# A decoder layer on one core: cross attention by chunks of queries, with self attention as side work between its steps

**Profile.** One profiled execution on the slowest core, in us unless ns is written; L12 is line 12 of the kernel. 1 busy time (PEld: TensorE's weight loads), 2 busy tenths in 40 slices (PEclk: granted clock), 3 DMA queues, 4 the chain that ended last, 5 costly groups with the idle time before them and its releaser, 6 DMA issues. The chain is left out here.

```text
span 917.0 us, 13802 instructions
## 1 busy us (share of the span) xinstructions
PE 819.6 (89%) x4844; PEld 396.8 (43%) x4845; DVE 292.4 (32%) x786; ACT 557.9 (61%) x793; POOL 119.4 (13%) x99
## 2 busy tenths in 40 slices
PE   2898999999899999999999999997999649999995
PEld 1453644444321111111111111112567539999995
DVE  5845345747431000000000000001144663333332
ACT  1686322222589999999999999996222113333332
POOL 0236450000030000000000000000000022333332
PEclk9998999999999999999999999998899669999998
DMA  9000050110107705900000000000921321111110
GB/s 250 13 0 1 0 171 9 57 37 21 54 4 134 89 1 217 231 2 1 1 1 1 1 1 1 1 1 2 320 82 57 110 75 35 48 51 55 55 47 21
DMA packets 31164, 51.73 MB, mean 56 GB/s; under 512 B 3596, under 2 KB 23184, under 8 KB 30992
## 3 DMA queue, kind: packets, MB, share of 16 engines
q1 hardware_dynamic: 24768, 35.37, 14.4%
q0 software_dynamic: 3664, 12.23, 4.4%
q10 hardware_dynamic: 2688, 3.51, 1.4%
HBM read 37.33 MB, written 14.42 MB: 56 GB/s over the span
## 5 line engine op out<-in xcount | busy, mean ns | idle before, releaser
L1097 ACT ACTIVATE pbuf<-psum 128x1024 f32<-128x1024 f32 x384 | 357.6, 1081 | 4.9 <-PE psum L716 4.3
L716 PE MATMUL psum<-pbuf,vbuf 128*17 128x512 f32 x1536 | 202.1, 598 | 7.1 <-DVE arena L1386 3.1
L703 PE MATMUL psum<-arena 64*128 64x512 f16 (+1 forms) x624 | 114.8, 387 | 16.5 <-ACT duo L1097 4.0
L1175 ACT ACTIVATE pbuf<-psum,duo 128x128 f32<-128x128 f32 x176 | 47.9, 383 | 102.3 <-PE psum L913 102.3
L703 PEld LDWEIGHTS psum<-arena 64*128 64x128 f16 (+1 forms) x624 | 29.3, 94 | 184.4 <-ACT pbuf L1097 162.2
L575 PE MATMUL psum<-arena 128*128 (+2 forms) x384 | 92.3, 392 | 8.1 <-POOL arena L416 7.4
L1019 ACT ACTIVATE pbuf<-psum 128x1024 f32<-128x1024 f32 x32 | 32.8, 1024 | 92.8 <-PE psum L575 92.7
L913 PEld LDWEIGHTS psum<-vbuf,duo 128*128 128x128 f32 x704 | 83.1, 194 | 1.0
L913 PE MATMUL psum<-vbuf,duo 128*128 128x128 f32 x704 | 83.3, 277 | 0.0
L1386 DVE COPY arena<-psum 128x512 f32<-128x512 f32 x12 | 8.3, 692 | 218.2 <-PE psum L716 218.2
L923 PE MATMUL psum<-arena,pbuf 128*128 x336 | 76.0, 379 | 0.0
(11 more groups left out here) (224 smaller groups left out, 798.9 us busy)
## 6 DMA issues: line engine op xcount, KB each, us to landing
w1e<-in_w SPq DMA_DIRECT2D x2, 4096.0 KB, 21.9
arena<-in_w SPq DMA_DIRECT2D x8, 1024.0 KB, 11.5
arena<-q_parts SPq DMA_DIRECT2D x24, 128.0 KB, 14.3
arena<-k_parts SPq DMA_DIRECT2D x24, 100.1 KB, 14.0
res<-in_x SPq DMA_DIRECT2D x4, 512.0 KB, 15.1
q_parts<-w1e SPq DMA_DIRECT2D x8, 256.0 KB, 2.4
q_whole<-arena SPq DMA_DIRECT2D x4, 512.0 KB, 3.4
x_rows<-pbuf SPq DMA_DIRECT2D x4, 512.0 KB, 3.0
```

The costliest lines, as they stand in the source:

```text
L703: mm = pe.matmul(bank(2 * (i % 3) + e, QC, n), kst[g][half, hf, t * P:t * P + n], qst[g][half, hf, qc * QC:qc * QC + QC], start=True, stop ...
L716: mm = pe.matmul(psum[32 * h:32 * h + VW, 6, :], vx[0:n, t, hh * VW:(hh + 1) * VW], p_slot(2 * t + h // 2)[0:n, (h % 2) * QC:(h % 2) * QC ...
L1097: act.activation(p_slot(i)[0:n, :], psum[0:n, pair:pair + 2, :].rearrange("p b n -> p (b n)"), ACT.Exp, scale=SCORE).then_inc(c_exp, 1)
L1175: ins = act.activation(hT[j][:, f, :], psum[:, 2 * j + f // 4, (f % 4) * P:(f % 4) * P + P], ACT.Gelu, bias=b1b[j][:, f:f + 1])
```

**Old kernel.**

| | before |
|---|---|
| median of three runs | 916.69 us (914.70 to 916.71) |
| the profiled execution's own time | 919.14 us |
| its span | 917.0 us |
| mean granted TensorE clock | 0.966 of full speed |
| TensorE busy (matmuls) | 819.6 us, 89% |
| ScalarE busy | 557.9 us, 61% |
| VectorE busy | 292.4 us, 32% |
| TensorE and ScalarE busy, 160 to 200 us (self stage) | 40.0 and 10.8 of 40 us |
| TensorE and ScalarE busy, 400 to 500 us (cross stage) | 92.6 and 100.0 of 100 us |

**Task.**

```python
def _L0_attn_ref(x, ...):                       # self attention
    theta_q = (x @ Wq.T + bq) / wavelengths + phase_bias      # theta_k likewise
    sim = cos(theta_q) @ cos(theta_k).T + sin(theta_q) @ sin(theta_k).T
    return softmax(sim / sqrt(128)) @ V @ Wo.T + bo

def _L0_xattn_ref(x, y, ...):                   # cross attention, 16 heads
    attn = softmax(q @ k.T / sqrt(16))          # q from x (2048 rows), k and v from y (1601 rows)
    return relu((attn @ v) @ W1 + b1) @ W2 + b2

x = x + _L0_attn_ref(_layernorm(x), ...)
x = x + _L0_xattn_ref(_layernorm(x), ctx_768, ...)
x = x + _L0_ffn_ref(_layernorm(x), ...)         # each token through its best one of 8 experts
```

**Patch.** The cross stage is turned round: it now goes by chunks of queries and, within a chunk, by groups of heads, 208 steps in one straight sequence. All keys are stacked in SBUF at its start; the stacked queries of a chunk are loaded chunk by chunk. So cross steps of chunk 0 can begin once unit 0 is finished. A schedule (`work_order`) puts unit 1, with the tail of unit 0 in it, then two of the eight pairs of unit 2 and part of the tail of unit 1 ahead of the first cross step. The other 14 pairs of units 2 and 3, and the tails, are side items that follow the second score group of a cross step: two half pairs of scores ("ss", 512 columns each) at steps k and k+2 and the values ("sv") at step k+5. The PSUM banks are dealt anew: two pairs for cross scores in place of three, two single banks for side items, and one for each of the two value accumulators. The exps of cross steps have six buffers of their own in SBUF. The first half of the experts' first weights is loaded when the last self unit is done, the other half after the cross stage; both were loaded in the cross stage before.

```diff
+def work_order():
+    scores = lambda s, i: [("ss", s, 2 * i), ("ss", s, 2 * i + 1)]
+    tail = lambda s: ([("den", s, 0)], [("wo", s, 0), ("wo", s, 1)], [("turn", s, 0), ("turn", s, 1)], [("q", s, 0), ("q", s, 1)])
+    lead, parts = [], dict(zip((0, 2, 4, 5), tail(0)))
+    for i in range(S_PAIRS):
+        lead += scores(1, i) + [("sv", 1, i - 1) if i else ("sv", 0, S_PAIRS - 1)] + parts.get(i, [])
+    lead += scores(2, 0) + [("sv", 1, S_PAIRS - 1), ("den", 1, 0)] + scores(2, 1) + [("sv", 2, 0), ("wo", 1, 0), ("wo", 1, 1), ("sv", 2, 1)]
+    steps = [[] for _ in range(STEPS + 2)]
+    for k, part in zip((2, 4), tail(1)[2:]):
+        steps[k] += part
+    for s, at in ((2, (60, 68, 72, 74)), (3, (120, 123, 127, 129))):
+        for k, part in zip(at, tail(s)):
+            steps[k] += part
+    for j in range(2, 2 * S_PAIRS):
+        s, i = 2 + j // S_PAIRS, j % S_PAIRS
+        k = 2 + 15 * j // 2 if s == 3 else 6 + 9 * (j - 2)
+        for back, item in zip((0, 2, 5), scores(s, i) + [("sv", s, i)]):
+            steps[k + back].append(item)
+    for u in range(NQ * NG - 1):
+        steps[MT * (u + 1) + 4].append(("ct", u, 0))
+    number, n = {}, 0
+    for items in [lead] + steps:
+        for item in items:
+            if item[0] in JOBS:
+                number[item] = n
+                n += 1
+    number[("ct", NQ * NG - 1, 0)] = n
+    return lead, steps, number
...
+        kst = arena[:, 0:4 * MP].bitcast(F16).rearrange("p (h m) -> p h m", h=2 * NG)
+        P0 = 4 * MP
+        p_x = [arena[:, P0 + 1024 * i:P0 + 1024 * i + 1024] for i in range(6)]
...
-        qst = [stack(w1e[:, 8324:8324 + T])] + [stack(arena[:, c:c + T]) for c in (4096, 0, 6144)]
-        kst = [stack(w1e[:, 6720 + 2:6720 + 2 + MP])] + [stack(arena[:, c:c + MP]) for c in (11396, 8192, 12998)]
...
+        SIDE, O_CROSS, O_SELF = 4, 6, 7
...
+            sp.wait_ge(k_stored, 48)
+            sp.wait_ge(v_evac, MT)
+            for later, (h0, h1) in enumerate(((0, HP), (HP, 2 * NG))):
                 for r in range(4):
                     for e in range(2):
-                        q_stack(0, r, e, u * QC, QC, st_q0)
-            for g in range(1, NG):
-                if g == 1:
-                    sp.wait_ge(q_mm, 2 * NQ)
-                    sp.wait_ge(q_split, NQ)
+                        sp.dma_start(kst[rows_of(r, e), h0:h1, 0:M], heads(k_parts, r, e, h0, h1)).then_inc(st_k[later], 16)
+            for c in range(NQ):
+                chunk = slice(c * QC, c * QC + QC)
+                sp.wait_ge(q_split, c + 1)
+                for j in range(2):
+                    sp.dma_start(q_parts[j, :, chunk].rearrange("(c p) t -> p c t", c=KD), q_hl[:, j]).then_inc(q_stored, 16)
+                sp.dma_start(q_whole[:, chunk].rearrange("(c p) t -> p c t", c=KD), qf).then_inc(q_stored, 16)
+                sp.wait_ge(q_stored, 48 * (c + 2))
+                if c >= 2:
+                    sp.wait_ge(c_mm, 2 * MT * NG * (c - 1))
                 for r in range(4):
                     for e in range(2):
-                        k_stack(sp, g, r, e).then_inc(st_ld[g], 16)
-                        q_stack(g, r, e, 0, T, st_ld[g])
-                if g == 2:
-                    sp.wait_ge(c_mm, 2 * MT * NQ)
-                    sp.wait_ge(c_tr, NQ)
-                    for k in range(KD):
-                        sp.dma_start(w1v[:, k, :].rearrange("p (e f) -> p e f", e=E),
-                                     a["w1"][:, k * P:k * P + P, :].rearrange("e p f -> p e f")).then_inc(ld_w1e, 16)
+                        sp.dma_start(qst[c % 2][rows_of(r, e)], heads(q_parts, r, e, 0, 2 * NG)[:, :, chunk]).then_inc(st_q[c], 16)
+            def w1(k):
+                sp.dma_start(w1v[:, k, :].rearrange("p (e f) -> p e f", e=E),
+                             a["w1"][:, k * P:k * P + P, :].rearrange("e p f -> p e f")).then_inc(ld_w1e, 16)
+            sp.wait_ge(s_pv, S_PAIRS * NQ)
+            w1(0)
...
+            sp.wait_ge(c_xo, NQ * NG)
+            w1(1)
...
+            def side(item):
+                kind, s, part = item
+                if kind == "sv":
+                    self_values(s, part)
+                    return
+                n, b = number[item], side_bank(item)
+                if n >= 2:
+                    pe.wait_ge(side_read[n % 2], n // 2)
+                if kind == "ss":
+                    mm = self_scores(b, s, part)
+                elif kind == "den":
+                    pe.wait_ge(acc_ok, s + 1)
+                    mm = pe.matmul(bank(b), ones[:, :], acc1, start=True, stop=True)
+                elif kind == "wo":
+                    pe.wait_ge(aT_ok, s + 1)
+                    for t in (2 * part, 2 * part + 1):
+                        mm = pe.matmul(psum[:, b, (t % 2) * D:(t % 2) * D + D], aT[:, t * P:t * P + P], wo_s, start=True, stop=True)
+                elif kind == "turn":
+                    pe.wait_ge(xn2_ok, s + 1)
                     for t in range(TPC):
+                        mm = pe.transpose(psum[:, b, t * P:t * P + P], xn2[:, t, part * P:part * P + P], ident[:, :])
+                elif kind == "q":
                     for k in range(KD):
+                        pe.wait_ge(*read(("turn", s, k)))
+                        mm = pe.matmul(bank(b), wq_x[:, k, part * P:part * P + P], xT[0][:, k, :], start=(k == 0), stop=(k == KD - 1))
+                elif kind == "ct":
+                    pe.wait_ge(c_evac, s + 1)
+                    for t in range(TPC):
+                        mm = pe.transpose(psum[:, b, t * P:t * P + P], oT[:, t * P:t * P + P], ident[:, :])
+                mm.then_inc(side_made[n % 2], 1)
...
-            with pe.Fori(1, NQ) as u:
-                self_unit(u)
-            pv(NQ - 1, S_PAIRS - 1)
-            def c_scores(u, g, qc, t, hf):
-                n = P if t < MT - 1 else MLAST
-                i = 2 * t + hf
-                if u == 0 and i == 2:
-                    pe.wait_ge(o_evac, NQ)
-                if i >= 3:
-                    pe.wait_ge(c_exp, 2 * MT * u + i - 2)
-                elif u:
-                    pe.wait_ge(c_exp, 2 * MT * u - (2 * MT - 1 - [24, 25, 23][i]))
+            for item in lead:
+                side(item)
...
-                if i >= 3:
-                    pe.wait_ge(c_exp, 2 * MT * u + i - 2)
...
+            def c_scores(k, hf):
+                u, t, c, g = unit(k)
+                n, i = P if t < MT - 1 else MLAST, 2 * k + hf
+                if t == 0 and hf == 0:
+                    if g == 0:
+                        pe.wait_ge(st_q[c], 128)
+                    if c == 0 and g < 2:
+                        pe.wait_ge(st_k[g], 128)
+                if i >= 2:
+                    pe.wait_ge(c_exp, i - 1)
                 for e in range(2):
                     half = slice(e * SW, (e + 1) * SW)
+                    mm = pe.matmul(bank(2 * hf + e, QC, n), kst[half, HP * g + hf, t * P:t * P + n], qst[c % 2][half, HP * g + hf, :],
                                    start=True, stop=True, tile_position=(e * SW, 0))
                 mm.then_inc(c_mm, 1)
+            def c_values(k):
+                u, t, c, g = unit(k)
                 n = P if t < MT - 1 else MLAST
+                pe.wait_ge(c_exp, 2 * k + 2)
+                if k == 0:
                     pe.wait_ge(o_clear, 1)
                 elif t == 0:
                     pe.wait_ge(c_evac, u)
                 for h in range(G):
                     hh = g * G + h
+                    mm = pe.matmul(psum[32 * h:32 * h + VW, O_CROSS, :], vx[0:n, t, hh * VW:(hh + 1) * VW],
+                                   p_x[(2 * k + h // 2) % 6][0:n, (h % 2) * QC:(h % 2) * QC + QC], start=(t == 0), stop=(t == MT - 1),
                                    tile_position=(0, 32 * h))
                 mm.then_inc(c_pv, 1)
...
+            for k in range(STEPS + 2):
+                if k < STEPS:
+                    c_scores(k, 0)
+                if k >= 2:
+                    c_values(k - 2)
+                if k < STEPS:
+                    c_scores(k, 1)
+                for item in steps[k]:
+                    side(item)
+            side(("ct", NQ * NG - 1, 0))
...
+            def side(item):
+                kind, s, part = item
+                if kind not in ("ss", "turn", "q"):
+                    return
+                from_pe = psum[:, side_bank(item), :]
+                act.wait_ge(*made(item))
+                if kind == "ss":
+                    i, h = part // 2, part % 2
+                    slot_free(s, i)
+                    ins = act.activation(pbuf[:, i % 4, h * QC:h * QC + QC], from_pe, ACT.Exp, scale=1.0 / math.sqrt(HD))
+                elif kind == "turn":
+                    act.wait_ge(q_stored, 48 * (s + 1))
+                    ins = act.copy(xT[0][:, part, :], from_pe)
+                elif kind == "q":
+                    act.wait_ge(ks_ok, 1)
```

(174 more changed lines are left out.)

303 lines of the change are left out of this document (52 added, 251 removed).

**Predicted.** TensorE was taken to bound the self stage, ScalarE the cross stage. Removing 65 and 12 us and adding 59, 16, 4 and 3 us gave +5 us, about 922 us, range 896 to 942.

**Effect.** The kernel now needs 1.1% more time.

The kernel after takes 925.75 us (median of four runs, 925.56 to 925.94), the kernel before in the same series 916.05 us (914.70 to 916.71). The ratio is 1.0108, with a 95% interval of 1.0090 to 1.0125: slower by about 9.7 us.

The account below looks back on a forecast made before the run.

Parts of the forecast that it names:

- the work removed: Self stage: taking out 14 pairs saves 65 us, and tails about 12 us more, 77 us in all.
- what the pairs cost the cross steps: Cross stage: the 14 pairs put between cross steps add 59 us there.
- the tighter buffers: Cross stage: without the third score buffer TensorE can't run ahead of ScalarE, some 4 us over 208 steps.
- the output turns: Cross stage: output turns, together with the wait for the first query chunk, add 3 us.
- the first wait: Cross stage: the wait for the first query chunk, within the 3 us shared with output turns.
- TensorE's need: Cross step: TensorE needs 0.53 us for both score groups and 0.99 us from values to next scores, about 1.52 us.
- its free time: Cross stage: TensorE has some 0.37 us free in each of 208 steps, 77 us in all.
- The cost of a pair: Cross steps: one pair costs 2 x 1.3 us for its half pairs of scores plus 1.6 us for values, 4.2 us.
- a lump too large for the gap: Cross steps: 1.38 us of scores exceed the free 0.37 us and perhaps 0.3 us of earliness, stalling exps 0.75 us.
- Tails: Cross stage: tails moved there, the last one now with two buffers, cost about 16 us.
- The other side: Cross stage: lumps fill TensorE's idle time, growth some 45 us against 77 us removed, 885 us; chance of faster 0.36.

**Why the prediction came out right, and which of its steps did not.**

**The direction and the size.** The forecast was 922 us, slightly slower; 925.75 us was measured (ratio 1.0108). Its idea was that the self work taken out of the stage ahead comes back in the cross steps, since they have no room left. That held: the cross stage starts 72.6 us earlier and takes 81.7 us more, where the forecast had 77 us removed and 82 us added. Inside these sums the work removed was put 5 us too high (65 us for the 14 pairs, 60 measured), what the pairs cost the cross steps 7 us too high (59, 52 measured) and the tighter buffers with the output turns 10 us too low (7, 17 by the medians below); the new order alone, put at nothing, came out 3 us below before. That these cancel to within 4 us is luck.

**The main cause of the measured loss is the third score buffer, not the side work.** The change deals PSUM banks to side work and leaves two pairs of banks to the cross scores. With all self units ahead of the cross steps again, but two buffers, the new kernel takes 929.84 us; the same with the third pair of banks back takes 912.80 us. By the medians the steps are: new order and layout, three buffers, 3.5 us less than before (ratio 0.9966, 0.9937 to 0.9994); two buffers 17.0 us more; 14 pairs and tails as side work 4.1 us less, an amount within the intervals of the two runs. That makes 9.4 us, against 9.7 measured.

Not all of the 17.0 us is the banks. The run with the third pair back also shares one bank among the output turns and moves the parts of the last tail. In the two traces the cross stage differs by 16.7 us: some 15 us in plain steps and output turns, where scores wait for a bank; 4.1 us in two steps behind the last tail, in which the values wait for VectorE, a matter of where the tail lies; and 2.8 us the other way in the tail itself. Part of the difference in the whole goes with the granted clock, which was 0.973 in the four quickest executions with three pairs (912.3 to 912.8 us) and at most 0.969 in any with two. At 0.965 to 0.966 the kernel took 930.6 and 933.4 us with two pairs and 918.7 and 920.7 us with three, 12 us less; the kernel before took 918.3 to 919.0 us at 0.966 to 0.967. So the gain of 3.5 us by the new order is not shown. Whether the side work would gain more beside a third pair of banks is open: no bank is left for it.

**The step that failed is the term for the tighter buffers.** The forecast said that without the third buffer TensorE can't run ahead of ScalarE, which holds, but priced it at 4 us over 208 steps and, with the first wait, 3 us for the output turns. Measured: 17 us in the whole, some 15 of them by the banks. In plain steps TensorE stands until an exp has ended, 1.86 in place of 1.81 us, some 10 us over 208 steps; a turn and the step after it, free with three buffers (1.84 and 1.93 us), cost more (1.94 and 2.21 us with two). The kernel before shows that three buffers let the exps run at their own pace: ScalarE idled 4.9 us in its whole cross stage. The Trainium skill, Perfetto Trace Analysis, section Optimization Strategy, says that the same gap repeating on the engine that should be saturated can mean too little SBUF or PSUM for the next tile. The trace agrees in part: a gap of 0.20 us repeated in every other step, and TensorE's idle time ahead of cross scores that an exp ended fell from 28.6 to 2.1 us with one more pair of banks; but that gap stood on TensorE, while on ScalarE, which sets the pace, the exps only start 0.93 in place of 0.90 us apart.

**TensorE's need was read right, its free time too large, and its use wrong.** The forecast read 1.52 us of work in a cross step of 1.89 us and so 0.37 us free, 77 us over 208 steps. With half of each exp left out, plain steps do fall to 1.52 us. But the 1.89 us were taken from six exps from the first start to the last end; exps start 0.90 us apart and overlap a little, and a plain step of the kernel before takes 1.81 us, so 0.29 us were free, 60 us over 208 steps. And around a lump the count is another: side work parts the two score groups that otherwise come back to back, a lone group takes 0.32 us to the next matmuls where two in a row take 0.53, and a score lump with the step after it needs 4.59 us of TensorE even with half exps, a value lump 5.15 us. The trace of the change has 4.79 and 5.47 us. Against two plain steps of 1.86 us TensorE's need explains 0.87 of the 1.07 us that a score lump costs and 1.43 of the 1.75 us of a value lump. So the cost of a lump is in the main TensorE's time less what two steps have free. The free time of plain steps is lost, since nothing is placed there and TensorE can't work ahead. The Trainium skill, TensorEngine Tiling (Array Packing), section Key Properties, says that a change of tiling mode drains TensorE. The traces fit it with 0.1 us for each parting of the score groups; no run here isolates it.

**The cost of a pair, put at 4.2 us, was 3.7 us** (52 in place of 59 us for 14). Its reason, a lump too large for the gap, did not hold: with lumps half as large a pair cost as much (3.7 to 3.9 us in both kernels, by how shared steps are split), and the kernel took 923.63 us, not the 904 us that this reason gave. With four of six matmuls left out of the side scores it took 909.49 us: less TensorE work helps, smaller portions of the same work do not.

**Removed work** was put at 65 us for 14 pairs; two pairs in a row in the loop before start 4.3 us apart, which makes 60 us. The timeline rows of one pair's scores and of its values overlap at their ends, so their lengths must not be added. **Tails:** 16 us was forecast; three tails cost the cross steps 24 us, of which the kernel before already had 7.9 us, so the added part was right, but for 3.9 us in two steps behind the last tail, which the forecast did not have.

**The other side**, 885 us by a cross stage that grows 45 us, failed because TensorE's idle time of the whole stage can't be used as one sum. The Trainium skill, Perfetto Trace Analysis, section Optimization Strategy, says that interleaving regimes with different contended engines may improve performance. Here it gained 4 us, not clear of the intervals, and cost the PSUM banks that were worth some 15.

**What to carry to other kernels.**

Before work of one stage is put into the idle time of another, count the buffers that it takes: one pair of PSUM banks was worth some 15 us here, more than three times what the side work gave. Idle time counts only where it lies next to the work, so take the time per step with and without the insertion from the trace, and the starts of neighbours rather than the lengths of their rows. And price the new layout without the new work: with all self units ahead of the cross steps, once with two and once with three score buffers, a loss of 10 us came apart into 17 us lost by one change and 4 us gained by the other. Of the kernels that leave nothing out, the quickest, 912.80 us, has no self unit between its cross steps. Last, look at the single steps that stand out of the sum: two of them held 3.9 us that only the place of a tail made.

**What the runs showed of the hardware.**

Two things were not expected. With two score buffers and four exp buffers the kernel before took 1035 us: waits that are harmless one by one closed into a ring of 2.52 us a step, 100.9 us of ScalarE's idle time being ended by the values.

And a step of 4.94 us with one of 2.67 us behind it, in place of 1.86 each, lie behind the query projection of the last tail. The values of a new cross unit wait there until VectorE has copied the output of the unit before out of its bank (L1329). That output was done at 492.3 us, but in VectorE's program the split of the tail's queries (four operations from 492.35 us on, the third of them L1254) stands ahead of the copy, so the copy starts at 495.54 us (timeline after the change):

```profile
494.13 0.39 PE L698 MATMUL psum<-w1e,arena 64*128 64x512 f16 x2 [0.53 <-ACT arena L1045]
494.22 1.21 DVE L1254 TENSOR_REDUCE qmost<-duo 128x1 f32<-128x1024 f32 x1
...
495.54 0.68 DVE L1329 COPY w1e<-psum 128x512 f32<-128x512 f32 x1
...
496.37 1.91 PE L712 MATMUL psum<-arena,vbuf 128*17 128x512 f32 x8 [1.85 <-DVE w1e L1329]
...
498.87 1.94 ACT L1045 ACTIVATE arena<-psum 128x1024 f32<-128x1024 f32 x2 [2.96 <-PE psum L698]
```

TensorE stands 1.85 us for it, and the granted clock is at half from 494.4 us on, so the values that follow take 1.91 in place of 1.05 us. The stretch, and one with a plain load (engines' busy time and clock after the change: PE, PEld, DVE, ACT, POOL, clock, DMA share, GB/s):

```profile
494.40:501.20 6.80, 4.95 (x24) 0.61 (x24) 1.79 (x3) 3.44 (x4) 0.00 (x0) 0.50 0.67 202
560.00:640.00 80.00, 72.74 (x520) 15.10 (x518) 5.64 (x15) 79.12 (x86) 0.00 (x0) 1.00 0.00 1
```

The two steps cost 3.9 us, about as much as the side work brought. They are the same with all self units ahead and two buffers (4.95 and 2.81 us), with the same wait of TensorE for VectorE (1.86 us). In the kernels with smaller lumps and with the third buffer back the tail's last parts lie later, and the copy comes ahead of the split. There both steps are gone, and the clock behind the split is whole; with the third buffer back 3.4 us at half clock lie some steps ahead, from 484.8 us on, where TensorE waited 2.34 us for the tail. Before the clock fell after the change, TensorE had stood 0.87 and 0.53 us between score groups; what made it fall stays open.
